# Last key tiles from SBUF straight to group 0's stack, and shift rows issued by SyncE

**Profiler page.** One profiled execution on the slowest core, in us unless ns is written; L12 is line 12 of the kernel. 1 busy time (PEld: TensorE's weight loads), 2 busy tenths in 40 slices (PEclk: granted clock), 3 DMA queues, 4 the chain that ended last, 5 costly groups with the idle time before them and its releaser, 6 DMA issues.

```text
span 268.9 us, 4773 instructions; the slowest of 8 cores (265.0 to 268.9 us)
## 1 busy us (share of the span) xinstructions
PE 232.8 (87%) x1633; PEld 154.5 (57%) x1633; DVE 200.6 (75%) x492; ACT 128.3 (48%) x240; POOL 120.7 (45%) x120
## 2 busy tenths in 40 slices
PE   4569886999989999999886997549999899999983
PEld 1345654687767878778564661115646566656552
DVE  2577599899999998979899279774877988873202
ACT  2364872853646454541525432005667656764421
POOL 4008591795577789988312900012326513212100
PEclk9999997999999999999999798556999999999999
DMA  6996029600202202023259035625998510000002
GB/s 151 295 257 195 0 55 241 177 2 0 48 13 60 59 2 59 0 62 63 42 114 175 19 87 119 139 67 101 157 249 154 133 20 4 0 3 3 0 2 78
DMA packets 32471, 22.90 MB, mean 85 GB/s; under 512 B 23486, under 2 KB 27070, under 8 KB 32064
## 3 DMA queue, kind: packets, MB, share of 16 engines
q1 hardware_dynamic: 31936, 22.57, 36.3%
q0 software_dynamic: 512, 0.03, 0.2%
HBM read 18.11 MB, written 4.46 MB: 84 GB/s over the span
## 4 chain that ended last, share of the span: by engine, by line
PE 53%; DVE 22%; DMA 11%; issue 6%; ACT 3%; SPq 2%; POOL 2%; DVEq 0%; POOLq 0%; ACTq 0%
PE ps L568 22%; PE ps L783 6%; PE ps L763 6%; DMA q_stk<-shift_t 5%; PE ps L735 5%; PE ps L574 3%; DVE ps L1165 3%; DMA raw<-in_w0r 3%; PE ps L580 2%; DVE ps L1183 2%; PE ps L823 2%; DVE stat L1124 2%; PE ps L676 2%; DMA k_stk<-kparts 1%; DVE masked L1399 1%
## 5 line engine op out<-in xcount | busy, mean ns | idle before, releaser
L1087 ACT ACTIVATE probs<-ps 128x1024 f32<-128x1024 f32 (+3 forms) x64 | 43.6, 709 | 48.4 <-PE ps L763 35.1
L1399 DVE CUSTOM_DVE_ANT_0 masked<-ps,stair 128x512 bf16<-128x512 f32 x64 | 41.5, 687 | 12.0 <-PE ps L735 11.7
L735 PE MATMUL ps<-k_stk,q_stk 96*128 96x512 bf16 x96 | 38.1, 430 | 4.6 <-DMA k_stk<-kparts 2.2
L481 POOL TENSOR_TENSOR prod_qk<-qkv 128x1024 f32<-128x1024 f32 x16 | 37.9, 2381 | 4.2 <-DVE ps L1183 3.2
L492 POOL TENSOR_TENSOR prod_av<-pe,qkv 128x1024 f32<-128x1024 f32 x15 | 35.7, 2398 | 7.9 <-ACT pe L972 7.9
L763 PE MATMUL ps<-q_stk,k_stk 98*128 98x256 bf16 (+5 forms) x256 | 31.9, 241 | 3.1 <-DMA q_stk<-shift_t 2.8
L763 PEld LDWEIGHTS ps<-q_stk,k_stk 98*128 98x128 bf16 x256 | 20.5, 100 | 14.0 <-DMA q_stk<-shift_t 4.0
L546 POOL TENSOR_SCALAR_AFFINE_SELECT probs<-probs 128x512 f32<-128x512 f32 x16 | 10.2, 638 | 40.2 <-ACT probs L1087 40.2
L452 POOL TENSOR_TENSOR rstd<-vare,neg_half 128x1 f32<-128x1 f32 x16 | 8.8, 550 | 42.0 <-DVE vare L1129 39.1
L533 POOL DMA_DIRECT2D q_stk<-shift_t x16 | 8.5, 534 | 37.4 <-DVE shift_t L1417 37.4
L1401 DVE TENSOR_REDUCE pmx<-ps 128x1 f32<-128x512 f32 x32 | 20.4, 683 | 5.0 <-PE ps L735 5.0
(11 more groups left out here) (176 smaller groups left out, 521.9 us busy)
## 6 DMA issues: line engine op xcount, KB each, us to landing
kparts<-part SPq DMA_DIRECT2D x16, 192.0 KB, 3.3
xs<-in_x SPq DMA_DIRECT2D x8, 256.0 KB, 6.4
k_stk<-kparts SPq DMA_DIRECT2D x8, 192.0 KB, 3.8
k_stk<-kparts SPq DMA_DIRECT2D x12, 128.0 KB, 4.8
k_stk<-kparts SPq DMA_DIRECT2D x4, 384.0 KB, 6.0
raws<-in_wq SPq DMA_DIRECT2D x4, 256.0 KB, 4.9
raws<-in_wff SPq DMA_DIRECT2D x4, 256.0 KB, 8.2
raws<-in_wk SPq DMA_DIRECT2D x1, 1024.0 KB, 7.7
```

The costliest lines, as they stand in the source:

```text
L481: g.tensor_tensor(prod_qk[:, d:d + h], q[:, d:d + h].unsqueeze(2).broadcast_to([P, h, HD, HKV]), k.unsqueeze(1).broadcast_to([P, h, HD, HK ...
L735: te.matmul(bank, q_stk[u % NSTK][0:KR, h, qt * P:(qt + 1) * P], k_stk[u % NSTK][0:KR, h, kh * HALF:(kh + 1) * HALF], start=True, stop=Tru ...
L1087: sc.activation(probs[:, n % P_RING, :, q0:QS], src, ACT.Exp, scale=SM_SCALE).then_inc(S["x_read"], 1)
L1399: v.tensor_tensor_reduce(masked[:, k % 2, :], src, stair[:, :], 1.0, -3.0e38, ALU.add, ALU.max, col).then_inc(S["s_read"], 1)
```

**Timings so far.**

| | before |
|---|---|
| time, median of 3 runs | 271.53 us (270.34 to 281.48) |
| profiled execution | 270.96 us, span 268.9 us |
| busy: PE, DVE, ACT, POOL | 87%, 75%, 48%, 45% |
| DMA | 22.90 MB, 32471 packets, queue 1 36.3% of 16 engines |
| share of the chain that ended last, DMA into q_stk from shift_t | 5% |
| share of the same chain, DMA into k_stk from kparts | 1% |

**Task.**

```python
q, k, v = (proj(wq), proj(wk), proj(wv))      # 32 heads of 16
q = _apply_rope(q, sin, cos)
k = _apply_rope(k, sin, cos)
scores = jnp.einsum('bnth,bnsh->bnts', q, k) * (1.0 / math.sqrt(h))
scores = jnp.where(causal, scores, -jnp.inf)
attn = jax.nn.softmax(scores, axis=-1)
out = jnp.einsum('bnts,bnsh->bnth', attn, v)
return jnp.einsum('btc,dc->btd', out.transpose(0, 2, 1, 3).reshape(B, T, C), wo)
```

**Modification.** Tile 7 of the keys (SyncE) and tile 6 (GpSimd) are copied part by part from `part` in SBUF into group 0's stack, which then loads only tiles 4 and 5 of its second half from DRAM. GpSimd also issues this load and the second query tile of the first four groups. SyncE issues the shift rows, in one transfer instead of two, ahead of one group's load each. The first SHIFT comes one piece later in the plan. The load and split of wo move from groups 1 and 2 to groups 5 and 6. EARLY remains 24.

```diff
@@ -119,7 +119,7 @@
     queue = [("S", u, n) for u in range(GROUPS) for n in range(len(PIECES)) if ("S", u, n) not in ahead]
     for u in range(GROUPS):
         at = queue.index(("S", u, len(PIECES) - 1)) + 1
-        queue.insert(min(at + (2 if u else 0), len(queue)), ("SHIFT", u))
+        queue.insert(min(at + (2 if u else 1), len(queue)), ("SHIFT", u))
     start, queue = queue[:START], queue[START:]
     plan, given, rate = ahead + start, 0, len(queue) / ((GROUPS - 1) * T - T // 2)
     project = [("PROJ", i, n) for i in range(NQT) for n in range(1 + 3 * DONE_C)]
@@ -150,7 +150,7 @@
 
 PROJECT_AT = ((GROUPS - 2) * T + 5, (GROUPS - 2) * T + 9)
 DONE_C = CH - 1
-EARLY, START = FIRST * HG + 2 * HG, 10
+EARLY, START = FIRST * HG + SECOND, 10
 PLAN = attention_plan()
 S_EVENTS = [e for e in PLAN if e[0] in ("S", "SHIFT", "OUT", "TURN")]
 S_AT = {e: n for n, e in enumerate(S_EVENTS)}
@@ -164,8 +164,8 @@
 
 
 
+WO_AT = GROUPS - FIRST + 1
 EARLY_AT = (0, 5, EARLY - 5)
-SECOND_EARLY = 2
 
 def build(nc, x_d, wq0_d, w0r_d, biases_d, wff_d, lb0_d, wq_d, wk_d, wv_d, wo_d, w1m_d, lb1_d,
           cos_d, sin_d, mask_d, out_d):
@@ -311,10 +311,51 @@
         tile1_in = [sem(f"tile1_in{n}") for n in range(FIRST)]
         second_in = [sem(f"second_in{n}") for n in range(FIRST)]
         shift_in = [sem(f"shift_in{n}") for n in range(NSTK)]
+        k6_in, k7_in = sem("k6_in"), sem("k7_in")
 
         x_t = x_d.rearrange("(t p) e -> t p e", p=P)
         rows = "(c p) e -> p c e"
         block = ctx.enter_context(nc.Block())
+
+        def of_group(parts, u):
+
+            return parts[u % 2, u // 2].rearrange("m (d h) s -> (m d) h s", h=HG)
+
+        def load_queries(eng, u, q0, q1, done):
+
+            at = 0
+            for n in range(NPARTS, 0, -1):
+                eng.dma_start(q_stk[u % NSTK][at:at + n * HD, :, q0:q1],
+                              of_group(qparts_d, u)[0:n * HD, :, q0:q1]).then_inc(done, 16)
+                at += n * HD
+
+        def load_keys(eng, u, k0, k1, done):
+            at = 0
+            for n in range(NPARTS, 0, -1):
+                eng.dma_start(k_stk[u % NSTK][at:at + n * HD, :, k0:k1],
+                              of_group(kparts_d, u)[(NPARTS - n) * HD:, :, k0:k1]).then_inc(done, 16)
+                at += n * HD
+
+        def shift_rows(eng, u):
+
+            slot = u % NSTK
+            eng.wait_ge(S["s_read"], S_AT[("SHIFT", u)] + 1)
+            eng.dma_start(q_stk[slot][KR:KR + 2, :, :].rearrange("r h s -> r (h s)"), shift_t[slot][:, :]).then_inc(shift_in[slot], 16)
+
+        def shift_landed(eng, u):
+            eng.wait_ge(shift_in[u % NSTK], (u // NSTK + 1) * 16)
+
+        def last_keys(eng, n, done):
+
+            for k, blocks in enumerate(((2, 4, 5), (1, 3), (0,))):
+                eng.wait_ge(S[("hi_r", "mid_r", "low_r")[k]], n + 1)
+                for b in blocks:
+                    eng.dma_start(k_stk[0][b * HD:(b + 1) * HD, :, JOBS[n][0] * P:(JOBS[n][0] + 1) * P],
+                                  part[buffer_of(n)][0:GF, 0, place(n, k), :]).then_inc(done, 16)
+
+        def written(eng, *jobs):
+            for n in jobs:
+                eng.wait_ge(parts_out[buffer_of(n)], parts_written(n))
 
 
         @block.sync
@@ -356,71 +397,39 @@
                     sp.dma_start(to[half, :, :, :, i * P:(i + 1) * P].rearrange("c m r s -> r (c m) s"),
                                  part[buffer_of(n)][half * GF:(half + 1) * GF].rearrange("r c m s -> r (c m) s")).then_inc(parts_out[buffer_of(n)], 16)
 
-            def of_group(parts, u):
-
-                return parts[u % 2, u // 2].rearrange("m (d h) s -> (m d) h s", h=HG)
-
-            def load_queries(u, q0, q1, done):
-
-                at = 0
-                for n in range(NPARTS, 0, -1):
-                    sp.dma_start(q_stk[u % NSTK][at:at + n * HD, :, q0:q1],
-                                 of_group(qparts_d, u)[0:n * HD, :, q0:q1]).then_inc(done, 16)
-                    at += n * HD
-
-            def load_keys(u, k0, k1, done):
-                at = 0
-                for n in range(NPARTS, 0, -1):
-                    sp.dma_start(k_stk[u % NSTK][at:at + n * HD, :, k0:k1],
-                                 of_group(kparts_d, u)[(NPARTS - n) * HD:, :, k0:k1]).then_inc(done, 16)
-                    at += n * HD
-
             def load_whole(u):
 
                 if u >= NSTK:
                     sp.wait_ge(S["x_full"], X_AT[("X", u - NSTK, T - 1)] + 1)
-                load_queries(u, 0, QS, first_in[u % NSTK])
-                load_keys(u, 0, SEQ, first_in[u % NSTK])
-
-            def written(*jobs):
-                for n in jobs:
-                    sp.wait_ge(parts_out[buffer_of(n)], parts_written(n))
-
-
+                load_queries(sp, u, 0, QS, first_in[u % NSTK])
+                load_keys(sp, u, 0, SEQ, first_in[u % NSTK])
 
             for n in range(len(JOBS)):
+                if n == len(JOBS) - 1:
+                    last_keys(sp, n, k7_in)
                 write_parts(n)
                 if n == JOBS.index((T // 2 - 1, "k")):
-                    written(n - 1, n)
+                    written(sp, n - 1, n)
                     sp.wait_ge(S["wq_r"], 1)
                     sp.wait_ge(S["wq_done"], CH)
                     for u in range(FIRST):
                         if u == 1:
                             sp.wait_ge(S["p2_full"], T)
-                        load_queries(u, 0, P, first_in[u])
-                        load_keys(u, 0, HALF, first_in[u])
-                elif n == JOBS.index((OWN[1], "q")) + 1:
-                    written(JOBS.index((OWN[1], "q")))
-                    for u in range(SECOND_EARLY):
-                        load_queries(u, P, QS, tile1_in[u])
-            written(*range(len(JOBS) - 3, len(JOBS)))
-            for u in range(SECOND_EARLY):
-                load_keys(u, HALF, SEQ, second_in[u])
-            for u in range(SECOND_EARLY, FIRST):
-                load_queries(u, P, QS, tile1_in[u])
+                        load_queries(sp, u, 0, P, first_in[u])
+                        load_keys(sp, u, 0, HALF, first_in[u])
+            written(sp, *range(len(JOBS) - 3, len(JOBS)))
+            load_keys(sp, 1, HALF, SEQ, second_in[1])
             for e in PLAN:
                 if e[0] == "SHIFT":
-                    sp.wait_ge(S["s_read"], S_AT[("SHIFT", e[1])] + 1)
-                    u = SECOND_EARLY + e[1]
-                    if u < FIRST:
-                        load_keys(u, HALF, SEQ, second_in[u])
-                    if e[1] == 1:
-                        for u in range(FIRST, NSTK):
-                            load_whole(u)
+                    shift_rows(sp, e[1])
+                    if e[1] == 0:
+                        for u in range(2, FIRST):
+                            load_keys(sp, u, HALF, SEQ, second_in[u])
+                    elif e[1] + FIRST - 1 < GROUPS:
+                        load_whole(e[1] + FIRST - 1)
+                    elif e[1] == WO_AT:
                         sp.wait_ge(S["v_full"], T)
                         sp.dma_start(wo_raw[:, :, :], wo_d.rearrange(rows, p=P)).then_inc(S["wo_in"], 16)
-                elif e[0] == "X" and e[2] == T - 1 and e[1] + NSTK < GROUPS:
-                    load_whole(e[1] + NSTK)
             for i in range(NQT):
                 sp.wait_ge(S["y_r"], i + 1)
                 sp.dma_start(out_d[i * P:(i + 1) * P, :], outs[:, i, :]).then_inc(S["y_out"], 16)
@@ -522,20 +531,19 @@
             products_av(T - 1, 0)
             rstd_of(T - 2, 2)
             rstd_of(T - 1, 2)
+            q4, k5, k6 = range(len(JOBS) - 4, len(JOBS) - 1)
+            written(pool, q4)
+            for u in range(2):
+                load_queries(g, u, P, QS, tile1_in[u])
+            last_keys(g, k6, k6_in)
+            written(pool, k5)
+            load_keys(g, 0, HALF, JOBS[k6][0] * P, second_in[0])
             for n in range(1, NSTK):
                 ones_row(n)
-
-            def shift_rows(u):
-
-                slot = u % NSTK
-                pool.wait_ge(S["s_read"], S_AT[("SHIFT", u)] + 1)
-                for n in range(2):
-                    g.dma_start(q_stk[slot][KR + n:KR + n + 1, :, :].rearrange("p h s -> p (h s)"),
-                                shift_t[slot][n * HG * NQT:(n + 1) * HG * NQT, :]).then_inc(shift_in[slot], 16)
+            for u in range(2, FIRST):
+                load_queries(g, u, P, QS, tile1_in[u])
 
             for e in PLAN:
-                if e[0] == "SHIFT":
-                    shift_rows(e[1])
                 if e[0] != "X":
                     continue
                 n, kb = X_AT[e], e[2]
@@ -545,7 +553,7 @@
                     diag = probs[:, n % P_RING, :, OWN.index(kb) * P:(OWN.index(kb) + 1) * P]
                     g.affine_select(out=diag, in_=diag, compare_op=ALU.is_ge, fill=0.0, base=0,
                                     pattern=[[0, HG], [1, P]], channel_multiplier=-1).then_inc(S["sel_r"], 1)
```

(12 more changed lines are left out.)

**After the run.** The kernel now needs 1.3% less time.

The kernel after takes 267.67 us (median, 266.92 to 268.32) where the kernel before took 271.52 us beside it. The ratio is 0.9871 with an interval of 0.9826 to 0.9917. That is 1.3% faster, or about 3.5 us. A median here is over all runs of a kernel, while a ratio leaves out those in which the cores of one die ran slow, so it need not be the quotient of the two medians.

A forecast was written before the change was run, and what follows sets the result against it. The path was taken to run through group 0's second-half keys, then TensorE as the limit. Terms 2.4 + 0.5 + 0.2 = 3.1 us off 271.5; predicted 268.3 us, between 265.8 and 271.2.

The forecast's parts named there:

- 1.6 us forecast for an earlier copy: First shift copy, after group 0's second-half keys: it should end near 174.9 us instead of 176.48.
- 0.8 us forecast for the shift rows: Behind the first shift copy: one SyncE issue of about 0.6 us replaces GpSimd's two taking 1.37, saving 0.8.
- Direct keys for group 0: Group 0's second half: direct copy removes both DRAM trips, but only 1.7 us counts, as VectorE is busy until 171.02.
- Group 1's keys "in time": Group 1's first second-half piece, now ahead of the shift copy: its keys land at about 172.7 us, causing no delay.
- landing time unchanged: Shift rows behind the first shift copy: their landing stays near 3.1 us when SyncE issues them.
- Later groups at most 0.6 us: Exponent-score stage: TensorE waited 2.8 us for shift rows, 2.2 before the first group, so later groups return at most 0.6.
- wo 0 to 0.5: Load of wo leaves group 1's stage for one with idle queues, worth 0 to 0.5 us.
- The slower side: Ahead of group 0's second half: GpSimd's fifteen transfers each cost well over 0.6 us, keys 5 us late, kernel 274 us.

**Why the prediction was right, and by which wrong steps.**

The time lay at 267.67 us, where 268.3 was forecast (its own sum, 3.1 off 271.5, gives 268.4), and the direction was right. Two of its terms were wrong and cancelled, which was luck: 1.6 us forecast for an earlier copy became a loss of 0.5, and 0.8 us forecast for the shift rows became 2.7. The lengths below are means of the eight cores of one profiled execution.

**The main cause.** The gain is the way from the first shift copy to the first exponent scores. It fell from 4.79 to 2.13 us once SyncE, ahead of its key loads, and not GpSimd issued the two shift rows, whose landing the first exponent scores wait for. With everything else of the change in place and the rows left on GpSimd, it stayed at 4.26 us and the kernel gained nothing (ratio 1.0007, interval 0.9975 to 1.004). With the rows on SyncE, the later loads in their new places and all keys loaded through DRAM as before, the kernel was as fast as the full change (0.9856 to its 0.9871). The gain is kept only because the big loads were moved as well: with the rows on SyncE and the loads and the 1 MB of wo (the output projection's weights) in their old places, group 2's rows took 9.60 us in the slowest core, TensorE waited up to 1.7 us for them, the stage of the exponent scores grew from 77.61 to 79.06 us, and the ratio was 1.0 (0.9953 to 1.0048).

**Direct keys for group 0.** The forecast said that VectorE would take group 0's second half at about 171 us, without the 1.7 us gap. It did, at 170.95 us in the slowest core.

**Group 1's keys "in time", the first shift copy 1.6 us earlier.** This step failed. The forecast had the keys at 172.7 us; they landed at 175.34 us. SyncE spent 4.7 us on the six direct copies (160.87 to 165.59 us) before it issued the write that group 1 depends on. The write began 2.56 us later than before (163.07 to 165.63), and the last transfer of the load took 4.52 us, where that of group 0's load had taken 3.84. TensorE waited 3.1 us for those keys, where it had waited 2.2 us for group 0's before. Because group 1's first piece now stands ahead of the shift copy in the plan, the copy came no earlier: 13.86 us behind the last eviction of key parts, as a mean, where it was 13.34 (the cores spread from 12.7 to 14.9 and from 13.0 to 13.8). With the direct copies taken out and the first SHIFT (the event of the shift copy) in its old place, the copy came at 13.61 us and the kernel was no slower. With the first SHIFT moved one piece forward, the copy came 1.9 us earlier, but on five of eight cores TensorE then waited for the same keys in front of the exponent scores, and 1.0 us of it was gone as a mean. With the write issued ahead of the six copies, the load was issued 0.97 us earlier and the copy came 1.0 us earlier. The mistake was to count when a transfer lands and not when its issuer gets to the next one.

**0.8 us for one issue instead of two, landing time unchanged.** Right in kind, wrong in size: the term measured 2.66 us. What failed is the unchanged landing. The forecast had about 0.6 us of issue and 3.1 us of landing behind the copy; on all eight cores the rows were there 1.84 to 1.87 us after SyncE began to issue them. Fewer issues alone did little: one transfer on GpSimd instead of two brought 0.1 us (4.26 to 4.15), and the rows needed 4.03 us from the end of the copy in both. What counted was the move to SyncE. It changed two things at once, the issuer and the order: SyncE issues the rows ahead of six key loads, while with the rows on GpSimd the first of these loads was issued 0.27 us before them. GpSimd's rows of the last group, with no load issued in the 8 us before, landed in 1.7 to 1.8 us, those of the group before it, with none either, in 3.1 to 3.6. So the runs do not part the issuer's share from that of the order. The Trainium skill, "DMA: Bandwidth & Descriptors", section "Latency and other measured facts", has a first byte at about 600 ns for the path of SyncE and about 1 us for that of GpSimd. The traces agree in direction for the first group, but the 2.0 us between 4.15 and 2.13 is far more than that 0.4.

**Later groups at most 0.6 us, wo 0 to 0.5.** The stage of the exponent scores became 0.72 us shorter (77.61 to 76.89), inside that. But the forecast took the new places of the loads for a small extra. They are a condition: rows and loads on one queue in the old order cost the stage 1.45 us (77.61 to 79.06). The Trainium skill, "DMA: Bandwidth & Descriptors", section "Queues, rings and completion order", says that SyncE has one ring on each DMA engine and that the descriptors of a ring are consumed in order. The 9.60 us of 4 KB behind wo and six loads agree with that, though in the kernel before a row on GpSimd's queue took 8.22 us in the same crowd, so the order within the queue is not shown to be the only reason.

**The slower side.** The forecast's danger was GpSimd's fifteen transfers ahead of group 0's second half at well over 0.6 us each. Each of the first six took about 0.58 us (3.49 in all), each of the next six 0.51 and each of the last three 0.55 (1.64 in all), and the last was issued by 160.96 us. VectorE took the first piece made of these keys at 170.95 us.

**What is left over.** The mean lengths give 2.5 us, the ratio 3.5 us. Of the difference, 0.3 us lies outside the spans: the profiled time less the slowest span was 2.06 us before and 1.72 us after. The end of the kernel took 0.33 us more (10.06 to 10.39 us). The lengths are of one execution each, and the stages ahead of them vary by some microseconds from core to core; no run settles the rest.

**What to carry to other kernels.**

A small transfer on which the next stage hangs is worth its own look: who issues it, and what is issued in front of it. Issuing it from SyncE ahead of the loads paid 2.7 us here, and only together with moving the megabyte that would have stood before a later one. Such a move changes issuer and order at once; to learn which of them pays, change the order alone as well.

When a transfer is replaced by several direct ones, count the issue time on the engine that issues them, 0.6 to 1.3 us each here, and look at which other load stands behind them in its program. The wait that is removed for one group can come back whole for the next.

When a copy is brought forward, look at what the in-order engine behind it still has to do first: of 1.9 us gained at the copy, 1.0 was lost to pieces placed ahead of its consumer.

**What the runs showed of the hardware.**

- The small transfer of the shift rows, 4 KB within SBUF: for the first group 4.03 us from the end of the copy to the landing on GpSimd, in one transfer (0.28 + 3.76) as in two (0.28 + 0.53 + 3.22), with six key loads just issued by SyncE. On SyncE, ahead of these loads, 1.86 us. On GpSimd with no load issued in the 8 us before, 1.7 to 1.8 us in one place and 3.1 to 3.6 in another, from issue to landing. The same 4 KB behind 1 MB and six loads on SyncE's queue: 7.75 to 9.60 us on seven cores.
- In the slowest cores TensorE's granted clock was 0.50 from 168 to 181 us, where TensorE had idle gaps, and came back some microseconds after the exponent scores began. It was still 0.50 in the stretch 181 to 186 us in both kernels, and 0.97 from 186 to 193 us, although the scores began 2.24 us earlier after the change (178.80 against 181.04). So in that core part of the earlier start was spent at 1.2 GHz. It is not so on every core: over the eight cores the granted clock of 181 to 186 us was 0.50 to 0.80 before, mean 0.63, and 0.50 to 1.00 after, mean 0.76. The row of the kernel after, from the table of stretches (PEclk is the third number from the end):

```profile
181.00:186.00 5.00, 5.00 (x36) 2.70 (x33) 2.09 (x5) 2.65 (x3) 0.64 (x1) 0.50 0.79 158
```

- In the last stretch the granted clock of that core was 0.61, against 0.96 in the slowest core before. The cores differ as much within one kernel (0.58 to 0.93 after, 0.60 to 0.98 before), so this does not show an effect of the change:

```profile
260.00:269.00 9.00, 2.70 (x9) 1.47 (x8) 1.28 (x2) 0.75 (x2) 0.00 (x0) 0.61 0.15 58
```

- The time outside the spans (the time less the slowest span) was 0.3 us less in the kernel after, and in every run of every changed kernel: 1.69 to 1.79 us against 1.98 to 2.09 for the kernel before. It was so with the rows left on GpSimd in two transfers as well (271.86 us with a slowest span of 270.1). Its cause is open.
